# Deformable sampling from SBUF-to-SBUF copies of v, attention rows normalised in place, and routing weights turned one step earlier

## The edit

Three edits.

1. The loads of `v_win` from HBM are replaced. For each of the window rows 3, 0, 4, 1 (`FETCHED`) and each half of the partitions, SP copies `v_tok` within SBUF, moved by 4 or 8 partitions, into `v_win` (60 partitions for rows 1 and 3, 56 for rows 0 and 4, 512 numbers each): 8 DMAs for a bl. The partitions at the image border get zeros once, early, by 8 small DMAs in place of the 8 that zeroed the HBM border. Row 2 is read from `v_tok` itself. The four stores to HBM stay, behind the fetches, for the slow path alone. DVE takes its rows in the order 2, 0, 1 (`VECTOR_ROWS`), PE adds the window rows in the order 2, 3, 0, 1, 4.
2. `norm` is gone: DVE multiplies `pr` in place by the reciprocals (128 x 256 instead of 128 x 128, as many instructions), and `turn` uses PE's transpose with the identity.
3. `turn_comb` comes before hidden(1, 0), spread(0) and spread(1) before hidden(1, 1); POOL's `base_out` waits until `comb_t` has been copied.

The diff:

```diff
--- before.py
+++ after.py
@@ -42,7 +42,7 @@
 
 VP = math.isqrt(XQ * VR * VWX - 1) + 1
 
-ROWS = (0, 1, 3, 2, 4)
+ROWS = (2, 3, 0, 1, 4)
 TILE = 32
 TG = P // TILE
 PE5, PE3 = 20, 9
@@ -52,7 +52,11 @@
 
 POOLED = (3, 4)
 
-PRODUCT_ORDER = ((0, 0), (0, 1), (0, 2), (1, 0), (1, 1), (1, 2))
+
+VECTOR_ROWS = (2, 0, 1)
+PRODUCT_ORDER = tuple((bl, dy) for bl in range(BL) for dy in VECTOR_ROWS)
+
+FETCHED = (3, 0, 4, 1)
 
 WARM = {"projection": 8, "conv5": 2, "weights": 3, "close_l0": 2, "route": 4}
 
@@ -129,7 +133,7 @@
         sq, lnv, rstd, xn = (ln_room[:, i * BL:(i + 1) * BL, :] for i in range(4))
         x1 = sb("x1", [P, BL, HW])
         v_tok = sb("v_tok", [P, BL, CELLS])
-        v_win = sb("v_win", [P, BL, K5, VWX * C])
+        v_win = sb("v_win", [P, BL, K5, CELLS])
         past = sb("past", [P, BL, 2 * NPT * XG])
         minus_ident = sb("minus_ident", [P, P])
         lmax = sb("lmax", [P, BL, XG])
@@ -166,7 +170,7 @@
         s_min = sb("s_min", [P, NPT * XG])
         s_v = sb("s_v", [P, W * C])
 
-        zeros = s_v[0:B * XQ, 0:2 * CELLS]
+        zeros = s_v[0:2 * XQ, 0:BL * CELLS]
 
         v_blocks = v_dram.rearrange("b y x c -> b (y x c)")[:, 0:XQ * VR * CELLS].rearrange(
             "b (q r n) -> b q r n", q=XQ, r=VR)
@@ -198,7 +202,6 @@
         t2 = late(HW, place="terms")
         pr = late(BH * IT, HW)
         prT = late(BH, IT * HW)
-        norm = late(BH * IT, P)
         att = late(HW)
         zt = late(HW)
         rt = late(HW)
@@ -256,7 +259,7 @@
         x_loaded = sem("x_loaded")
         pads_zero = sem("pads_zero")
         zeros_set = sem("zeros_set")
-        v_cleared = sem("v_cleared")
+        edges_cleared = sem("edges_cleared")
         ones_set = sem("ones_set")
         idle_set = sem("idle_set")
         diag5_set = sem("diag5_set")
@@ -385,13 +388,31 @@
 
         route_step = [sem(f"route_step{bl}") for bl in range(BL)]
         v_stored = [sem(f"v_stored{bl}") for bl in range(BL)]
-        v_windowed = [sem(f"v_windowed{bl}") for bl in range(BL)]
+        v_above = [sem(f"v_above{bl}") for bl in range(BL)]
+        v_below = [sem(f"v_below{bl}") for bl in range(BL)]
         slow_loaded = [sem(f"slow_loaded{bl}") for bl in range(BL)]
 
 
         def grid(ap):
 
             return ap.rearrange("p (y x) -> p y x", y=H)
+
+        def edge_rows(bh, dy):
+
+            p0, p1_ = half(bh)
+            n = abs(dy - K5 // 2) * XQ
+            return (p0, p0 + n) if dy < K5 // 2 else (p1_ - n, p1_)
+
+        def inner_rows(bh, dy):
+
+            p0, p1_ = half(bh)
+            n = abs(dy - K5 // 2) * XQ
+            return (p0 + n, p1_) if dy < K5 // 2 else (p0, p1_ - n)
+
+        def window(bl, dy):
+
+            row = v_tok[:, bl, 0:VW] if dy == K5 // 2 else v_win[:, bl, dy, 0:VW]
+            return bass.AP(row.tensor, row.offset, [list(row.ap[0]), [C, K5], [GC, XG], [1, GC]])
 
         def tokens(tile, bl, bh, xl):
 
@@ -501,25 +522,27 @@
                 sp.dma_start(wts[:, CUTS[i]:CUTS[i + 1]], A_w[:, CUTS[i]:CUTS[i + 1]]).then_inc(w_loaded[i], 16)
 
             sp.wait_ge(zeros_set, 1)
-            for r in (0, VR - 2):
-                for b in range(B):
-                    sp.dma_start(v_blocks[b, :, r:r + 2, :].rearrange("q r n -> q (r n)"),
-                                 zeros[b * XQ:(b + 1) * XQ, :]).then_inc(v_cleared, 16)
-            sp.wait_ge(v_cleared, 2 * B * 16)
+            for dy in FETCHED:
+                for bh in range(BH):
+                    e0, e1 = edge_rows(bh, dy)
+                    sp.dma_start(v_win[e0:e1, :, dy, :], zeros[0:e1 - e0, :].rearrange("p (b n) -> p b n", b=BL)
+                                 ).then_inc(edges_cleared, 16)
+            sp.wait_ge(edges_cleared, len(FETCHED) * BH * 16)
             for bl in range(BL):
                 sp.wait_ge(v_copied, bl + 1)
+                for dy in FETCHED:
+                    for bh in range(BH):
+                        d0, d1_ = inner_rows(bh, dy)
+                        s0 = d0 + (dy - K5 // 2) * XQ
+                        sp.dma_start(v_win[d0:d1_, bl, dy, :], v_tok[s0:s0 + d1_ - d0, bl, :]).then_inc(
+                            (v_above if dy < K5 // 2 else v_below)[bl], 16)
+            for bl in range(BL):
                 for bh in range(BH):
                     p0, p1_ = half(bh)
                     inside = v_blocks[BL * bh + bl, :, 2:2 + H, :].rearrange("q y n -> y q n")
                     sp.dma_start(inside, v_tok[p0:p1_, bl, :]).then_inc(v_stored[bl], 16)
             for bl in range(BL):
                 sp.wait_ge(v_stored[bl], 16 * BH)
-                for bh in range(BH):
-                    p0, p1_ = half(bh)
-                    rows = bass.AP(v_dram.tensor, v_blocks[BL * bh + bl, 0, 0].offset,
-                                   [[CELLS, H], [VR * CELLS, XQ], [1, K5 * CELLS]])
-                    sp.dma_start(v_win[p0:p1_, bl, :, :].rearrange("p y n -> p (y n)"),
-                                 rows).then_inc(v_windowed[bl], 16)
             for bl in range(BL):
                 sp.wait_ge(res_done, bl + 1)
                 sp.dma_start(out[:, bl * HW:(bl + 1) * HW], res[:, bl, :]).then_inc(out_stored, 16)
@@ -595,10 +618,9 @@
 
             def products(bl, dy):
 
-                pool.wait_ge(v_windowed[bl], 16 * BH)
+                pool.wait_ge(v_below[bl], 16 * BH * len(POOLED))
                 pool.wait_ge(a5_copied, bl + 1)
-                row = v_win[:, bl, dy, 0:VW]
-                win = bass.AP(row.tensor, row.offset, [list(row.ap[0]), [C, K5], [GC, XG], [1, GC]])
+                win = window(bl, dy)
                 weights = a5_rows_sb[:, bl, dy - AR, :].rearrange("p (d x) -> p d x", d=K5)
                 g.tensor_tensor(prod[:, bl, dy, :, :].rearrange("p d (x c) -> p d x c", c=GC), win,
                                 weights.unsqueeze(3).broadcast_to([P, K5, XG, GC]),
@@ -623,6 +645,7 @@
                 with pool.If(is_far > 0):
 
                     pool.wait_ge(samp_done, bl + 1)
+                    pool.wait_ge(v_stored[bl], 16 * BH)
 
                     pos = s_pos[:, bl, :, :].rearrange("p c n -> p (c n)")
                     for axis in range(2):
@@ -685,6 +708,7 @@
             for bl in range(BL):
                 pool.wait_ge(x2_done, bl + 1)
                 pool.wait_ge(t2_done, bl + 1)
+                pool.wait_ge(combT_copied, BL)
                 g.tensor_tensor(base_out[:, bl, :], t2[:, bl, :], x2[:, bl, :], ALU.add).then_inc(base_done, 1)
 
         @block.scalar
@@ -976,11 +1000,12 @@
 
             def products(bl, dy):
 
-                if dy == 0:
-                    dve.wait_ge(v_windowed[bl], 16 * BH)
+                if dy == K5 // 2:
+                    dve.wait_ge(v_copied, bl + 1)
                     dve.wait_ge(a5_done, bl + 1)
-                row = v_win[:, bl, dy, 0:VW]
-                win = bass.AP(row.tensor, row.offset, [list(row.ap[0]), [C, K5], [GC, XG], [1, GC]])
+                else:
+                    dve.wait_ge(v_above[bl], 16 * BH * (K5 // 2))
+                win = window(bl, dy)
                 v.tensor_tensor(prod[:, bl, dy, :, :].rearrange("p d (x c) -> p d x c", c=GC), win,
                                 a5_rows(bl, dy, dy + 1)[:, 0].unsqueeze(3).broadcast_to([P, K5, XG, GC]),
                                 ALU.mult).then_inc(prod_done, 1)
@@ -1046,8 +1071,8 @@
                     v.reciprocal(prinv[:, bl, :, bh], prsum[:, bl, :, bh]).then_inc(prinv_done, 1)
                     dve.wait_ge(prinv_done, BH * bl + bh + 1)
                     for it in range(IT):
-                        v.tensor_scalar(norm[:, bl, bh * IT + it, :], w("ident"), prinv[:, bl, it, bh:bh + 1], None,
-                                        ALU.mult).then_inc(norm_done, 1)
+                        v.tensor_scalar(pr[:, bl, bh * IT + it, :], pr[:, bl, bh * IT + it, :],
+                                        prinv[:, bl, it, bh:bh + 1], None, ALU.mult).then_inc(norm_done, 1)
 
             def copy_turned(bl):
                 dve.wait_ge(pT_done, 2 * bl + 2)
@@ -1084,9 +1109,9 @@
             far_terms(1, 0)
             far_terms(1, 2)
             for bl in range(BL):
-                for dy in range(K5 - len(POOLED)):
+                for dy in VECTOR_ROWS:
                     products(bl, dy)
-                    if bl and dy == 1:
+                    if bl and dy == VECTOR_ROWS[0]:
                         flags(0)
                         flags(1)
             mask_sums(0)
@@ -1448,8 +1473,8 @@
                     for it in range(IT):
                         for jt in range(IT):
                             c0 = jt * HW + it * P
-                            last = mm(bank(bl, bh)[:, c0:c0 + P], pr[:, bl, bh * IT + it, jt * P:(jt + 1) * P],
-                                      norm[:, bl, bh * IT + it, :])
+                            last = nc.tensor.transpose(bank(bl, bh)[:, c0:c0 + P],
```

(11 more changed lines are left out.)

## What the kernel has to compute

```python
# layer 0: gated deformable convolution
h = gelu(conv1x1(x, proj1)); u = h
h = dwconv5x5(h)
v = h @ inproj_w + inproj_b                       # xproj
x1 = gelu(LN(dwconv3x3(h)))
offset = x1 @ off_w + off_b                       # per pixel, 8 groups, 9 points, (x, y)
m = softmax over the 9 points of (x1 @ mask_w + mask_b)
out = sum over points of m * bilinear(v padded by zeros, point + offset)
attn = conv1x1(out @ outproj_w + outproj_b, conv_w)
x = conv1x1(u * attn, proj2_w) + shortcut
# layer 1: t = tokens of x, xn = LN(t)
w = softmax_j(a_i + b_j + (xn_i * wc) . xn_j);  att = w @ xn
z, r, f = tanh(..), sigmoid(..), sigmoid(..) of [xn, att];  t = t + r * xn + f * z
# layer 2: 8 experts, the best 2 of the softmaxed logits, renormalised
y = LN(t);  t = t + y + sum_e combine[:, e] * (gelu(y @ w1[e] + b1[e]) @ w2[e] + b2[e])
```

## The kernel as it stood

| | |
|---|---|
| median of 3 runs | 101.66 us (100.95 to 102.34) |
| profiled execution | 101.21 us, of which span 99.3 us |
| PE busy | 87.2 us (88%), 1109 records |
| PE weight loads busy | 58.3 us (59%) |
| DVE busy | 60.1 us (61%), 149 instructions |
| ACT busy | 45.5 us (46%) |
| POOL busy | 31.7 us (32%) |
| mean granted TensorE clock | 0.966 |

### Its profile

The page is one execution under the profiler, slowest core; times in us unless marked ns, Lnnn a source line. Parts: engine busy times, 40 slices in busy tenths (PEclk is TensorE's granted clock), DMA queues, the critical chain, the costliest instruction groups (busy, mean ns, idle before and its releaser), DMA issues.

```text
span 99.3 us, 2669 instructions
## 1 busy us (share of the span) xinstructions
PE 87.2 (88%) x1109; PEld 58.3 (59%) x1109; DVE 60.1 (61%) x149; ACT 45.5 (46%) x100; POOL 31.7 (32%) x47
## 2 busy tenths in 40 slices
PE   4989999999978999119999999898999997799980
PEld 1446568558948998013473476574977785564330
DVE  1269673215899929579603416697830969827770
ACT  0470076479887110100003344869535889785000
POOL 7979988500034729779200000000000000400000
PEclk9999999999999999955599999999999999999999
DMA  1996000000448999600000000000000000000003
GB/s 27 367 424 241 23 0 7 0 7 0 160 103 219 219 239 201 139 0 7 3 7 0 0 7 0 0 0 0 0 0 7 0 0 0 0 0 0 0 7 109
DMA packets 1869, 6.26 MB, mean 63 GB/s; under 512 B 288, under 2 KB 800, under 8 KB 1600
## 3 DMA queue, kind: packets, MB, share of 16 engines
q1 hardware_dynamic: 1424, 4.66, 17.9%
q10 hardware_dynamic: 432, 1.42, 3.7%
HBM read 5.16 MB, written 0.92 MB: 61 GB/s over the span
## 4 chain that ended last, share of the span: by engine, by line
PE 56%; DMA 16%; DVE 13%; ACT 6%; SPq 2%; issue 2%; DVEq 0%; ACTq 0%
PE ps L1193 55%; DMA v_win<-v_padded 13%; DMA v_padded<-v_tok 3%; ACT prod L804 2%; SPq L521 2%; DVE prod L984 2%; ACT prod L867 1%; DVE smax L1025 1%; DVE prod L1059 1%; ACT upad L702 1%; DVE res L1188 1%; DVE prod L1063 1%; DVE v_tok L922 1%; DVE ln_room L975 1%; SPq L514 1%
## 5 line engine op out<-in xcount | busy, mean ns | idle before, releaser
L1193 PE MATMUL ps<-terms,wts 64*128 64x256 f32 (+4 forms) x72 | 12.5, 365 | 1.8 <-DVE terms L958 0.9
L1193 PE MATMUL ps<-prod,ident 32*32 32x512 f32 (+1 forms) x216 | 10.3, 755 | 3.7 <-DVE prod L984 3.7
L688 POOL TENSOR_TENSOR terms<-terms 128x256 f32<-128x256 f32 x2 | 1.5, 750 | 36.3 <-DVE terms L1075 36.3
L1193 PEld LDWEIGHTS ps<-terms,wts 128*128 128x128 f32 (+1 forms) x72 | 9.1, 189 | 3.8 <-issue 1.4
L1193 PE MATMUL ps<-prod,wts 128*64 128x256 f32 (+1 forms) x56 | 10.8, 394 | 0.2
L984 DVE TENSOR_TENSOR prod<-v_win,ps 128x1280 f32<-128x1280 f32 x6 | 8.6, 1481 | 3.6 <-DMA v_win<-v_padded 3.6
L603 POOL TENSOR_TENSOR prod<-v_win,a_rows_sb 128x1280 f32<-128x1280 f32 x4 | 9.6, 2413 | 3.1 <-DMA v_win<-v_padded 3.1
L1193 PEld LDWEIGHTS ps<-prod,ident 32*32 32x32 f32 (+1 forms) x216 | 5.2, 118 | 7.6 <-issue 6.4
L1193 PEld LDWEIGHTS ps<-prod,wts 128*64 128x64 f32 (+1 forms) x56 | 6.0, 158 | 3.6 <-DVE prod L1183 1.3
L611 POOL TENSOR_TENSOR terms<-ym,near_hat 128x864 f32<-128x864 f32 x2 | 4.0, 2024 | 12.1 <-DVE ym L950 12.1
L1193 PE MATMUL ps<-idle 128*128 128x512 bf16 x19 | 6.6, 486 | 1.3 <-DVE idle L873 1.3
(11 more groups left out here) (182 smaller groups left out, 172.2 us busy)
## 6 DMA issues: line engine op xcount, KB each, us to landing
v_win<-v_padded SPq DMA_DIRECT2D x4, 640.0 KB, 9.2
wts<-in_w ACTq DMA_DIRECT2D x1, 984.0 KB, 8.1
wts<-in_w SPq DMA_DIRECT2D x1, 640.0 KB, 7.7
v_padded<-v_tok SPq DMA_DIRECT2D x4, 128.0 KB, 3.0
wts<-in_w ACTq DMA_DIRECT2D x1, 280.0 KB, 4.1
x_in<-in_x SPq DMA_DIRECT2D x1, 256.0 KB, 3.2
out<-res SPq DMA_DIRECT2D x2, 128.0 KB, 1.9
wts<-in_w SPq DMA_DIRECT2D x1, 193.0 KB, 3.9
```

The source lines that it names most:

```text
L688: g.tensor_tensor(base_out[:, bl, :], t2[:, bl, :], x2[:, bl, :], ALU.add).then_inc(base_done, 1)
L1193: return nc.tensor.matmul(out_, lhsT, rhs, start=start, stop=stop, skip_group_check=True)
```

## Expected

The prediction took the `v_win` load, which idles PE and leaves the window sum at the lower clock, as the bound. Gains 2.9 + 2.2 + 0.3 + 0.4 = 5.8 us gave 95.4 or 95.9, forecast 95.6, range 94.4 to 98.6.

## On the chip

Faster: a run takes 6.1% less time than it did.

The changed kernel takes **95.33 us** (median of 4 runs, 94.69 to 95.69) against 101.69 (100.95 to 102.34, 4 runs): ratio 0.939, 95% interval 0.933 to 0.945. The forecast was 95.6, with a range of 94.4 to 98.6. Some executions of one and the same kernel end 1.5% or more above its fastest; the medians of the experiments contain them and the ratios leave them out on both sides, so a ratio is not quite the quotient of two medians.

What follows compares the result with a forecast made beforehand.

Steps and rivals of the forecast that it cites:

- The wait: Before the window sum: without the wait for the `v_win` load, PE begins the sum 2.9 us earlier.
- The step on the fetches: Sixteen fetches on SP, 0.64 us per issue from 24.1, landing 3.3 us later: the last there at 37.0.
- the worse case: Fetch issues on SP: if one in four takes 1.24 us, the mean is 0.79 and the last lands at 39.3.
- The clock: Window sum: PE's gap shrinks to 0.74 us, the clock stays at 1.00, 200 records take 7.07 us, 2.2 less.
- Rival C: Window sum stays at the lower clock, so 2.2 us is not gained: 97.8 us; chance 0.12.
- rival E: Fetches take 1.24 us each to issue, the last lands at 46, the wait is replaced: 100.5 us; chance 0.04.
- Attention: In-place normalisation and transposes: PE starts 0.27 us later, transposes take about 0.12 each, `attend` starts 0.3 us earlier.
- Experts: Turns before hidden(1, 0), `cparts` ending 0.44 us earlier, hidden(1, 0) 0.2 later: 0.4 us gained.
- Rival B: Clock falls in `turn` because transposes leave PE half busy, later PE work slows: 99.0 us; chance 0.14.
- Rival D: Fetches below 86 GB/s make the kernel slower, the sum ending 7.4 us after the last landing; chance 0.04.

Runs made afterwards that it cites:

- e4: Kernel before plus 15 idle bfloat16 matmuls on PE ahead of the window sum, wait on `v_win` kept: 99.92 us, ratio 0.979.
- e5: Kernel before plus 30 idle float32 transposes on PE ahead of the window sum: 99.58 us, ratio 0.980.
- e7: Changed kernel without POOL's new wait, so `base_out` runs early, PE's new order kept: 95.91 us, ratio 0.945 to the kernel before.
- e8: Changed kernel with each fetch split into two DMAs of half the columns, 32 issues for the same bytes: 106.19 us, ratio 1.045 to the kernel before.
- e2: Kernel before with only the in-place normalisation and the transposes of the attention: 101.23 us, ratio 0.991.
- e3: Kernel before with only the experts' edit, turns and spreads moved and `base_out` delayed: 101.40 us, ratio 1.000.
- e10: Changed kernel with DVE's attention steps reordered, including `t0h` behind the copies and bl 0's copy after the last normalisation: 94.43 us, ratio 0.936 to the kernel before.

## Looking back

### Why the prediction was right, point by point

- **The wait (-2.9).** Right in mechanism and size, -2.86. The step on the fetches was too optimistic: 0.83 us each, not 0.64, and the first went out 0.7 later, while the landing took 2.3 instead of 3.3; so the last lands at 39.5 instead of 37.0 and the cover is 2.6 us. The 0.79 that I had worked out as the worse case was nearer, but not for its reason: no issue took 1.24, all took about 0.77. The stores' issue time was the wrong row for it; in the changed kernel the stores still take 0.60.
- **The clock (-2.2).** Right, -2.38: the pause of 0.81 us left it at 1.00, and 200 records took 6.87, a little less than the convolution's pace gave (7.07). e4 shows that the pause was the cause, since closing it alone brings the sum to 6.92.
- **Rival C** is excluded by the same numbers, **rival E** by the slowest of 16 issues, 0.89 us.
- **Attention (-0.3).** The mechanism was right and the size too small, -0.77. The mis-sized term is the in-place step, which is paid four times. A step of 256 columns was put at 0.41, from another operation with two scalars; an image then takes 0.86. It took 0.35, the two together 0.62 and an image 0.72, so the fourth is normalised at 67.1 instead of half a microsecond later. As predicted, the copy of bl 0 and then `attend` follow right behind it. The transposes cost 0.116 each (e5), near the 0.12 that I took as a guess between two bounds.
- **Experts (-0.4).** The size was right (-0.50), and so was the mechanism: `cparts` is 0.5 earlier once `base_out` is away, the turns follow hidden(0, 1) without a pause (80.79), and hidden(1, 0) starts 2.54 us after hidden(0, 0), 2.50 before. The prediction charged 0.2 for that delay, which was 0.04. e7 shows that without the earlier `cparts` the order gains nothing, as the prediction said.
- **Rival B** had 0.14. The clock did not fall in `turn`. Its condition did not come about either: PE was not half busy but busy for 0.90 to 0.94 of each microsecond from 65 to 68, at a granted clock of 1.00. The Trainium skill's rule on transposes, which stood behind the rival, fails in e5.
- **Rival D** had 0.04. Its condition, 86 GB/s or slower, was far off: 1.90 MB passed in about 14.7 us (24.8 to 39.5), some 130 GB/s, and the page's rate row shows 146 to 153 in most of its slices. That is the pace of SP's issues (e8). It says nothing of the 217 that I took from the stores or of the 190 that I estimated from the Trainium skill: what rate the fetches could reach if they were issued faster, no run shows. The prediction also read more into the Trainium skill ("DMA: Bandwidth & Descriptors", "Rules for kernel authors") than stands there: its border for mostly overhead is 64 KB, and the fetches have 112 and 120 KB. e8 confirms the rival's price.
- **What I did not foresee** is the +0.75 at the start. The 5x5 convolution began at 6.52 in the profile before and at 7.24, 7.00 and 7.41 in three profiles of the changed kernel. In e2, e3, e4 and e5, whose code up to there is that of the kernel before, it began at 7.72, 7.28, 7.04 and 7.28, and at 6.62 in e10. It is scatter of the input stage from one execution to the next, and the profile before is the earliest of all. It hid the 0.47 by which the attention gained more than forecast: without it the stages give 6.6 us, not the 5.8 of the forecast. That the profiled execution came out 0.1 from the forecast's 95.4 is luck; the medians fell by 6.4 us.

### What to carry to other kernels

A wait on a transfer that leaves PE idle can cost twice, as here: the wait, and the work behind it at the lower clock. The two can be told apart with a few idle matmuls in the gap, and the second part is had without touching the transfer. When a few large dependent DMAs are cut into many small ones, price the issues first: here their number set when the last one lands, and doubling it turned 6% of gain into 4.5% of loss. An off-path instruction on POOL can lengthen a DVE step on the path; look for a step that takes twice as long as its twin. What it gains to remove it depends on whether the next engine is waiting for that step.

### What the runs showed of the hardware

- Float32 transposes of 128x128 by the identity: one record, 0.116 us each back to back (30 in 3.49, e5), against 0.24 for the matmul with its two records (16 in 3.84). They kept the granted clock at 1.00.
- A copy from SBUF to SBUF of 56 or 60 partitions took SP 0.77 us to issue, the same with 2 KB and with 1 KB a partition; a store of 64 partitions to HBM took 0.60 in the same trace. In e8 the reader of the last copy was released 2.3 us after the start of its issue.
- The eight zero fills into `v_win` took 0.68 us each to issue, those into HBM before 0.32; they are over long before the first fetch at 24.8:

```profile
L528 SPq DMA_DIRECT2D v_win<-s_v x8: 631/675/882, 4.6 to 9.8; - x8
```

- Two DVE steps of 128x32 took 0.81 us beside a POOL addition of 128x256 and 0.31 without it (e7 against the changed kernel). One of the two took 0.71 and ended 0.05 behind the addition, in e7 and in the kernel before.
